# Splitting the heavy layers' weights and activations on VectorE and ScalarE alone, and a denser order of the routing work

## The chip, the cores and the metric

One core of one Trainium2 chip runs the whole program. The metric is the device time of one execution in microseconds (us). A core has five engines that run their own instruction streams and meet at semaphores: TensorE (PE in the rows; its weight loads are PEld), VectorE (DVE), ScalarE (ACT), GpSimd (POOL) and SyncE (SP), which only issues transfers. "q" behind an engine's name is its instruction queue.

## The reference, cut to what matters

A graph attention layer over 4096 tokens of width 512 comes first (it is not touched here). Behind it stands a conditional feed-forward layer:

```
y      = layernorm(x);  light = gelu(rms(y)*gl @ w1l + b1l) @ w2l + b2l          # 512 -> 256 -> 512, every token
s      = y @ routing_token
50 x:    a = eps*log(8) - eps*logsumexp((s+b)/eps);  b = -relu(s+a)              # coordinate descent
chosen = top_k(exp((s+a+b)/eps), 512)
heavy  = gelu(rms(y[chosen])*gh @ w1h + b1h) @ w2h + b2h                         # 512 -> 2048 -> 512, 512 tokens
out    = x + light + scatter(chosen, score * heavy)
```

## The kernel before, in words

All of the change lies in `feed_forward`, the last stage, which begins at about 645 us of the span. Every float32 matrix product is done as three float16 products: each operand is split into a high half (the value rounded to float16) and a low half (the rest), and high x high, high x low and low x high are added in PSUM (`PASSES`).

**The order on TensorE** is written out by hand. Its own loop runs over 416 "products", matmuls of 128x512: 192 of the light first layer (line 1998; 8 groups of 512 tokens, 24 products each), then 32 tiles of 128 tokens with 7 products each (one bias product, line 2010, and six, line 2015). The routing is threaded between these products: after each product `between()` issues whatever has that number. `TOTAL_AT` holds the 50 sums of the coordinate descent (line 1930), `ROUND_AT` the ten rounds of the search for the 512th largest score (line 1934), `PREFIX_AT` the prefix sums, `HOT_AT` the 32 one-hot products that turn chosen positions into token numbers (line 1950), `FOUND_AT` the end of these (line 1955), `TURN_AT` the four transposes of the gathered rows (line 1963). Three of the 50 sums stand behind a wider gap (`PER_GAP`), where ScalarE takes a logarithm and new exponentials. TensorE stops at such a part until its input is there, and the products behind it stop with it.

**VectorE** follows the same numbers by `results(begin, end)`, which issues the evictions (line 1677) of the tiles that TensorE is through with by then. PSUM has two tile buffers (`ps_o`), so tile t cannot start before tile t-2 was evicted. In between VectorE does the descent (line 1693), the low halves of the light hidden layer (`low_hidden`, line 1665), the search, the one-hots (line 1824), the four low pieces of the first quarter of the heavy weight (`low_up(0, k)`, line 1670, in search rounds 2 to 5), and `positions()` (lines 1704 to 1711: eight small instructions on constants and stored positions).

**Routed rows.** Once the token numbers are there (line 1834), GpSimd gathers the 512 chosen rows by four indirect DMAs (line 1618); VectorE takes their statistics (line 1724), 14 small instructions of a reciprocal root, and scales them (line 1840); TensorE transposes them.

**Heavy layers.** The first has 16 chunks c of 128 hidden units, 12 matmuls each (line 2028), into four PSUM buffers; a quarter u of four chunks waits for the low halves of its weight. Per chunk ScalarE computes the gelu (line 1921), VectorE the high half (line 1854) and the low half (line 1856), behind one `low_up`. The second layer's weight comes in four quarters: ScalarE scales a quarter in place (line 1894), copies its high half (line 1896), and GpSimd subtracts to get the low half (line 1627). The second layer is 192 matmuls (line 2037), and each of its four results takes two VectorE instructions (1862, 1865) before GpSimd scatters it (line 1631).

## Time and profile before

| | us |
|---|---|
| median of 3 runs | 898.53 (895.43, 898.53, 903.25) |
| the profiled execution, its own time | 903.86 |
| its span, first to last instruction | 902.1 |
| feed-forward's first matmul | 651.4 |
| heavy first layer, first matmul | 786.8 |
| heavy second layer, first matmul | 852.0 |
| its last result leaves PSUM | 893.6 |

Over the whole span TensorE is busy for 75%, VectorE 65%, ScalarE 51%, GpSimd 50%. These shares are averages over stages with different limits: nothing that lies before 645 us is changed, and the rows below are all from behind it. In a row of matmuls the time of a line overlaps the next, so the number of matmuls in a run of them, and its length, give the time of one.

### The profile page before, as it was taken

The page shows a single profiled execution, that of the slowest core. Times are in us where ns is not written, and L with a number is a line of the kernel's source. Part 1 is how long each engine was busy: PE and PEld are TensorE (multiplying, and loading weights), DVE is VectorE, ACT ScalarE, POOL GpSimd, SP SyncE. Part 2 cuts the span into 40 slices and gives each one's busy share as a digit, 9 for nine tenths or more (in the row PEclk, how much of TensorE's full clock was granted, in tenths as well). Part 3 has the DMA queues.
Part 4 walks back from the last instruction along what each step waited for, and adds up shares of the span by engine and source line. Part 5 has one row for each costly group of instructions (what it writes and reads, how often), then busy time and mean ns, then how long its engine had stood idle before and what let it go on. Part 6 is the DMA issues. An engine that isn't in the chain of part 4 may idle for free. (4 is left out here: it accounts for less than half of the span.)

```text
span 902.1 us, 10476 instructions
## 1 busy us (share of the span) xinstructions
PE 673.7 (75%) x3209; PEld 325.5 (36%) x3209; DVE 590.7 (65%) x1685; ACT 464.5 (51%) x707; POOL 448.9 (50%) x426
## 2 busy tenths in 40 slices
PE   5666666666950567789988899997399888685796
PEld 2423333332420223234434344443154444332342
DVE  4897875888974446688685988754234698666311
ACT  3768697966860224356564677675257700154100
POOL 2254466589517777777666675740100244344000
PEclk9868878978885688899999999998599998797898
DMA  9999999999938656699977787312478476530000
GB/s 339 398 398 397 328 333 395 410 387 411 387 135 244 196 178 178 178 290 320 227 238 260 247 287 241 103 66 82 163 277 292 160 267 203 194 105 0 1 24 23
DMA packets 82821, 211.22 MB, mean 234 GB/s; under 512 B 13124, under 2 KB 14148, under 8 KB 82760
## 3 DMA queue, kind: packets, MB, share of 16 engines
q1 hardware_dynamic: 59784, 139.60, 41.9%
q0 software_dynamic: 22976, 70.90, 25.9%
q8 instruction: 28, 0.46, 0.2%
q14 instruction: 33, 0.27, 0.1%
HBM read 166.85 MB, written 43.61 MB: 233 GB/s over the span
## 5 line engine op out<-in xcount | busy, mean ns | idle before, releaser
L864 POOL DMA_INDIRECT y_src<-qytab,idx x160 | 164.3, 1027 | 56.3 <-issue 46.3
L452 DVE FIND_INDEX8 raw<-ones,adj_sb 128x8 uint32<-128x1032 f32 x128 | 154.5, 1226 | 0.0
L903 PE MATMUL u_bank<-y_src,diag 128*128 128x512 f32 x320 | 146.2, 604 | 4.2 <-ACT diag L965 4.2
L1058 DVE CUSTOM_DVE_ANT_0 dot_junk<-own_src,y_src,rk 128x512 f32<-128x512 f32 x160 | 110.4, 749 | 54.4 <-DMA y_src<-qytab,idx 52.6
L564 ACT ACTIVATE counted_junk<-adj_sb 128x4096 f16<-128x4096 uint32 x32 | 115.9, 3622 | 14.6 <-DMA adj_sb<-in_adj 14.6
L921 PE MATMUL o_bank<-wv,mix_t 128*128 128x512 f16 x384 | 98.7, 412 | 29.3 <-DVE mix_t L1090 29.3
L687 PE MATMUL ps_q<-m_hl,y_t 128*128 128x512 f16 x384 | 104.0, 410 | 12.5 <-ACT q L581 6.6
L1613 POOL DMA_INDIRECT out<-res,tok x32 | 31.8, 995 | 105.1 <-DVE res L1677 102.3
L903 PEld LDWEIGHTS u_bank<-y_src,diag 128*128 128x128 f32 x320 | 59.4, 194 | 68.3 <-issue 67.8
L386 POOL TENSOR_SCALAR y<-xg,mv,rstd 128x512 f32<-128x512 f32 x32 | 66.7, 2085 | 32.2 <-DMA qytab<-y 31.6
L667 PE MATMUL ps_t<-ident,y_rows 128*128 128x128 f16 x256 | 23.9, 248 | 62.1 <-POOL y_rows L391 62.1
L921 PEld LDWEIGHTS o_bank<-wv,mix_t 128*128 128x128 f16 x384 | 37.4, 104 | 82.4 <-DVE mix_t L1090 32.2
L391 POOL TENSOR_TENSOR y_rows<-y,y_rows 128x512 f16<-128x512 f32 x32 | 37.1, 1160 | 46.7 <-ACT y_rows L570 46.6
L2028 PE MATMUL ps_h<-wv,w1h_sb 128*128 128x512 f16 x192 | 46.8, 409 | 16.4 <-DVE w1h_sb L1670 16.3
L1097 DVE CUSTOM_DVE_ANT_0 x<-val,x_tok 128x512 f32<-128x512 f32 x32 | 22.2, 694 | 52.8 <-ACT val L989 49.6
L965 ACT ACTIVATE diag<-ident,z 128x128 f32<-128x128 f32 x160 | 49.9, 389 | 12.4 <-DVE z L1082 12.4
L2015 PE MATMUL ps_o<-w2l_hl,g_hl 128*128 128x512 f16 x192 | 54.3, 398 | 0.0
L575 ACT ACTIVATE y_t<-ps_t 128x1024 f16<-128x1024 f16 x32 | 32.8, 1026 | 39.2 <-PE ps_t L667 39.2
L1998 PE MATMUL ps_h<-res,w1l_hl 128*128 128x512 f16 x192 | 50.6, 393 | 2.9 <-DMA res<-y2ttab 2.8
L878 POOL DMA_INDIRECT nattab<-shares,tok x32 | 32.4, 1012 | 37.7 <-DVE shares L1126 28.6
L851 POOL DMA_INDIRECT own_src<-qytab,tok x32 | 32.5, 1016 | 37.2 <-POOLq L84 15.4
L687 PEld LDWEIGHTS ps_q<-m_hl,y_t 128*128 128x128 f16 x384 | 31.4, 101 | 41.4 <-issue 17.6
(340 smaller groups left out, 1235.7 us busy)
## 6 DMA issues: line engine op xcount, KB each, us to landing
adj_sb<-in_adj SPq DMA_DIRECT2D x32, 2048.0 KB, 12.1
xg<-in_x SPq DMA_DIRECT2D x8, 1024.0 KB, 13.0
qytab<-y SPq DMA_DIRECT2D x32, 256.0 KB, 10.9
qytab<-q SPq DMA_DIRECT2D x32, 256.0 KB, 10.4
x1tab<-x SPq DMA_DIRECT2D x32, 256.0 KB, 4.1
y2ttab<-y_t SPq DMA_DIRECT2D x32, 256.0 KB, 3.6
res<-y2ttab SPq DMA_DIRECT2D x8, 1024.0 KB, 5.9
res<-x1tab SPq DMA_DIRECT2D x8, 1024.0 KB, 6.1
```

The source lines that it names most:

```text
L386: pool.tensor_scalar(y32[:, t % 4], xg[:, g % 2, s], mv[:, g % 2, s, 0:1], rstd[:, g % 2, s:s + 1], ALU.subtract, ALU.mult).then_inc(y_rea ...
L452: last = dve.max_index(raw[:, t // GROUP % 2, t % GROUP, r * FIRST:(r + 1) * FIRST], ones8[:, :], adj_sb[:, t % ADJ, r, :])
L564: act.activation(counted_junk[:, :].rearrange("p (r j) -> p r j", r=SEGS), adj_sb[:, t % ADJ, :, 0:SEG].bitcast(U32), ACT.Sign, accum_out= ...
L687: pe.matmul(ps_q[t % 2][:, :], y_t[:, t % 3, e, c, :], m_hl[:, c, f, :], start=(c == 0 and e + f == 0), stop=False, skip_group_check=True)
L864: pool.indirect_dma_start(out=y_src[:, c % RING, :], out_offset=None, in_=qy_rows, in_offset=bass.IndirectOffsetOnAxis(ap=idx[:, u, n:n + ...
L903: pe.matmul(u_bank[b][:, :], diag[:, (CHUNK0[u] + n) % DIAGS, :], y_src[:, (CHUNK0[u] + n) % RING, :], start=(n == 0), stop=False, skip_gr ...
L921: pe.matmul(o_bank[u % 2][:, :], mix_t[:, u % 2, k, e, :], keep["wv"][:, k, f, :], start=(k == 0 and e + f == 0), stop=False)
L965: ins = act.activation(diag[:, (CHUNK0[u] + n) % DIAGS, :], keep["ident"][:, :], ACT.Copy, scale=z[:, u, n:n + 1])
L1058: dve.tensor_tensor_reduce(out=dot_junk[:, c % JUNK], in0=own_src[:, u % QR, 0], in1=y_src[:, c % RING], scale=1.0, scalar=rk[:, TILES[u], ...
L1998: last = pe.matmul(ps_h[2 * (g % 2) + c][:, :], w1l_sb[:, e, k, c * P:(c + 1) * P], y_in_t[g % 2][:, :, k, f, :], start=(k == 0 and e + f ...
L2015: last = pe.matmul(ps_o[t % 2][:, :], g_hl[:, g, e, c, s * P:(s + 1) * P], w2l_sb[:, f, c, :], start=False, stop=(c == HIDDEN - 1 and e == 1))
L2028: last = pe.matmul(ps_h[c % 4][:, :], w1h_sb[:, k, e, c * P:(c + 1) * P], y_rt_t[:, k, f, :], start=(k == 0 and e + f == 0), stop=(k == KC ...
```

## The change

Numbers of the order: the three gaps go from 23 products to 13, the first search round from 28 products behind the last sum to 20, one-hots from two per product to four, the transposes from 30 products behind `FOUND_AT` (5 apart) to 50 (4 apart). So the last sum moves from product 210 to 180, `FOUND_AT` from 355 to 309, the first transpose from 385 to 359.

VectorE: `positions()` moves into the first gap; `low_up(0, k)` moves from the search rounds to right behind the token numbers; evictions stand between the four statistics. In the heavy first layer the high half of the gelu moves to ScalarE, and the low half of the second weight comes to VectorE in 16 pieces (`low_down(u, i)`, 128x512 each, `DOWN_PIECES` says how many per chunk). ScalarE no longer scales that weight in place, and splits its quarters at chunks 0, 2, 4, 6 (before: 4, 6, 8, 10). ScalarE's last gelus of the light layer now come behind the last exponential. The final results take one VectorE instruction each; base and bias are combined ahead.

```diff
-PER_STEP, PER_GAP = 3, 23
+PER_STEP, PER_GAP = 3, 13
...
-FIRST_ROUND = TOTAL_AT[-1] + 28
+FIRST_ROUND = TOTAL_AT[-1] + 20
 ROUND_AT = [FIRST_ROUND + PER_ROUND * r for r in range(ROUNDS)]
...
-HOT_AT = [FIRST_HOT + t // 2 for t in range(NT)]
+HOT_AT = [FIRST_HOT + t // 4 for t in range(NT)]
 FOUND_AT = HOT_AT[-1] + 1
-TURN_AT = [FOUND_AT + 30 + 5 * b for b in range(ROUTED // P)]
+TURN_AT = [FOUND_AT + 50 + 4 * b for b in range(ROUTED // P)]
...
+DOWN_PIECES = [min(16, max(0, c - 2) + max(0, c - 12)) for c in range(HH // P)] + [16]
...
-                def low_down(u):
-                    pool.wait_ge(down_high, 2 * (u + 1))
-                    pool.tensor_tensor(down_half(u, 1), raw_down[u], down_half(u, 0), ALU.subtract).then_inc(down_low, 1)
...
-                for u in range(KC):
-                    low_down(u)
...
+                def low_down(u, i):
+                    dve.wait_ge(down_high, u + 1)
+                    dve.scalar_tensor_tensor(w2h_sb[:, u, 1, i], res[:, u, i], YS, w2h_sb[:, u, 0, i], ALU.mult, ALU.subtract
+                                             ).then_inc(down_low, 1)
...
                         take_log(turn)
                         recentre(turn + 1)
+                        positions()
...
-                results(TOTAL_AT[-1], TOTAL_AT[-1] + 14)
...
                     if r < HIDDEN:
                         low_hidden(7, r)
-                    elif r - HIDDEN < KC:
-                        low_up(0, r - HIDDEN)
                     results(shown, ROUND_AT[r])
...
-                positions()
                 results(shown, PREFIX_AT)
...
-                results(FOUND_AT, TURN_AT[0] - 16)
+                for k in range(KC):
+                    low_up(0, k)
+                shown = FOUND_AT
                 for b in range(B):
+                    results(shown, FOUND_AT + 14 + 7 * b)
+                    shown = FOUND_AT + 14 + 7 * b
...
                 for c in range(HC):
                     if c < HC - KC:
                         low_up(c // KC + 1, c % KC)
-                    dve.wait_ge(u_act, c + 1)
-                    dve.tensor_scalar(up_hl[:, c, 0, :], up_g32[:, c % 2], YS, None, ALU.mult).then_inc(u_high, 1)
+                    for i in range(DOWN_PIECES[c], DOWN_PIECES[c + 1]):
+                        low_down(i // KC, i % KC)
                     dve.wait_ge(u_high, c + 1)
                     dve.scalar_tensor_tensor(up_hl[:, c, 1, :], up_g32[:, c % 2], YS, up_hl[:, c, 0, :], ALU.mult,
                                              ALU.subtract).then_inc(u_low, 1)
+                pick.step(dve.tensor_scalar(share[:, :], gains[:, :], 1.0 / ZS, None, ALU.mult))
                 dve.wait_ge(base_in, 16 * B)
                 dve.wait_ge(b2_in, 16)
                 for b in range(B):
+                    dve.scalar_tensor_tensor(base[:, b], b2h_row[:, :], gains[:, b:b + 1], base[:, b], ALU.mult, ALU.add
+                                             ).then_inc(base_ready, 1)
+                dve.wait_ge(base_ready, B)
+                for b in range(B):
                     dve.wait_ge(d_full, b + 1)
-                    dve.scalar_tensor_tensor(fin[:, b], ps_h[b][:, :], 1.0 / ZS, b2h_row[:, :], ALU.mult, ALU.add
-                                             ).then_inc(d_read, 1)
-                    dve.wait_ge(d_read, b + 1)
-                    dve.scalar_tensor_tensor(fin[:, b], fin[:, b], gains[:, b:b + 1], base[:, b], ALU.mult, ALU.add
+                    dve.scalar_tensor_tensor(fin[:, b], ps_h[b][:, :], share[:, b:b + 1], base[:, b], ALU.mult, ALU.add
                                              ).then_inc(fin_ready, 1)
 
             @block.scalar
...
 
                 def split_down(u):
                     act.wait_ge(down_in[u], 16)
-                    act.activation(raw_down[u], raw_down[u], ACT.Copy, scale=YS).then_inc(down_high, 1)
-                    act.wait_ge(down_high, 2 * u + 1)
-                    act.activation(down_half(u, 0), raw_down[u], ACT.Copy).then_inc(down_high, 1)
+                    act.activation(down_half(u, 0), raw_down[u], ACT.Copy, scale=YS).then_inc(down_high, 1)
 
                 exps(0)
                 done = 0
...
                         exps(turn + 1)
                 act.wait_ge(final_ready, 1)
                 act.activation(weights[:, 0:NT], args[:, 0:NT], ACT.Exp).then_inc(exp_ready, 1)
+                for j in range(done, NG * HIDDEN):
+                    activate(j // HIDDEN, j % HIDDEN)
+                    if j % HIDDEN == HIDDEN - 1:
+                        halve(j // HIDDEN)
                 for u in range(KC):
                     for k in range(KC):
                         split_up(u, k)
...
                     wait(act, u_low, c - 1)
                     act.activation(up_g32[:, c % 2], ps_h[c % 4][:, :], ACT.Gelu, bias=b1h_sb[:, c:c + 1], scale=1.0 / ZS
                                    ).then_inc(u_act, 1)
-                    if 4 <= c < 4 + 2 * KC and c % 2 == 0:
-                        split_down(c // 2 - 2)
+                    act.wait_ge(u_act, c + 1)
+                    act.activation(up_hl[:, c, 0, :], up_g32[:, c % 2], ACT.Copy, scale=YS).then_inc(u_high, 1)
+                    if c < 2 * KC and c % 2 == 0:
+                        split_down(c // 2)
 
             @block.tensor
             def _(pe):
...
                     last.then_inc(u_full, 1)
                 pe.wait_ge(u_low, HC)
                 pe.wait_ge(u_act, HC)
-                pe.wait_ge(down_low, KC)
+                pe.wait_ge(down_low, KC * KC)
                 for b in range(B):
                     for c in range(HC):
                         for e, f in PASSES:
```

Three places of the order carry the prediction, all in VectorE's queue, since TensorE waits for VectorE there. The first is the first gap of the descent (`log_a`, `logits`, `centre`, `args` lead to the next exponentials on ScalarE, `junk` is a step of the descent, which TensorE's next sum waits for). Before:

```order
L1698 TENSOR_SCALAR log_a<-log_a 128x1
L1699 TENSOR_SCALAR logits<-log_a,centre 128x1
L1685 TENSOR_SCALAR centre<-logits,s_top 128x1
L1686 TENSOR_SCALAR args<-logits,centre 128x33
L1687 TENSOR_SCALAR args<-args 128x33
L1693 TENSOR_SCALAR junk,part_sum<-weights 128x32
```

Now:

```order
L1687 TENSOR_SCALAR args<-logits,centre 128x33
L1688 TENSOR_SCALAR args<-args 128x33
L1705 CAST slots<-w2h_sb 128x512
L1706 CAST facts<-p_i 128x32
L1707 CAST facts<-t_i 128x32
L1708 CAST pos_i<-nat 128x32
L1709 TENSOR_SCALAR pos_part<-pos_i 128x32
L1710 TENSOR_SCALAR pos_part<-pos_i 128x32
L1711 CAST facts<-pos_part 128x32
L1712 CAST facts<-pos_part 128x32
L1694 TENSOR_SCALAR junk,part_sum<-weights 128x32
```

The eight instructions of `positions()` now stand ahead of the first step of the next segment; on TensorE 13 matmuls of the light layer stand beside this chain where there were 23.

The second is VectorE's queue behind the token numbers (`res` is an eviction, `stats_r` and `mv_r` the statistics of a gathered block, `w1h_sb` a piece of the heavy weight's low half). Before:

```order
L1834 CAST token<-token_f 128x4
L1677 SCALAR_TENSOR_TENSOR res<-ps_o,res 128x512 x2
L1724 BN_STATS stats_r<-w2h_sb 128x6
L1725 BN_AGGR mv_r<-stats_r 128x2
L1724 BN_STATS stats_r<-w2h_sb 128x6
L1725 BN_AGGR mv_r<-stats_r 128x2
```

Now:

```order
L1832 CAST token<-token_f 128x4
L1666 SCALAR_TENSOR_TENSOR w1h_sb<-raw_up,gain_h,w1h_sb 128x512 x4
L1678 SCALAR_TENSOR_TENSOR res<-ps_o,res 128x512 x2
L1725 BN_STATS stats_r<-w2h_sb 128x6
L1726 BN_AGGR mv_r<-stats_r 128x2
L1678 SCALAR_TENSOR_TENSOR res<-ps_o,res 128x512
L1725 BN_STATS stats_r<-w2h_sb 128x6
```

Four weight pieces came in ahead of everything else, and one eviction between each two statistics.

The third is VectorE's queue in the heavy first layer (`g_hl` is the activations' halves, `w1h_sb` the next quarter's low half, `w2h_sb` the second weight's). Before, the last transposed rows (`wv`), the last evictions and one chunk:

```order
L1847 TENSOR_TENSOR wv<-ps_h,wv 128x4x128 x2
L1677 SCALAR_TENSOR_TENSOR res<-ps_o,res 128x512 x3
L1670 SCALAR_TENSOR_TENSOR w1h_sb<-raw_up,gain_h,w1h_sb 128x512
L1854 TENSOR_SCALAR g_hl<-raw_up 128x512
L1856 SCALAR_TENSOR_TENSOR g_hl<-raw_up,g_hl 128x512
```

Now, the last evictions and chunks 0 to 2:

```order
L1678 SCALAR_TENSOR_TENSOR res<-ps_o,res 128x512 x7
L1666 SCALAR_TENSOR_TENSOR w1h_sb<-raw_up,gain_h,w1h_sb 128x512
L1857 SCALAR_TENSOR_TENSOR g_hl<-raw_up,g_hl 128x512
L1666 SCALAR_TENSOR_TENSOR w1h_sb<-raw_up,gain_h,w1h_sb 128x512
L1857 SCALAR_TENSOR_TENSOR g_hl<-raw_up,g_hl 128x512
L1666 SCALAR_TENSOR_TENSOR w1h_sb<-raw_up,gain_h,w1h_sb 128x512
L1671 SCALAR_TENSOR_TENSOR w2h_sb<-res,w2h_sb 128x512
L1857 SCALAR_TENSOR_TENSOR g_hl<-raw_up,g_hl 128x512
```

Seven evictions stand behind the last transposed rows where there were three. The high half left the queue, and from chunk 2 on a piece of the second weight took its place; no instruction of GpSimd's computing stands beside them any more.

## Rows read from the trace of the kernel before

**Rows 1.** Stages: length; PE, PEld, DVE, ACT, POOL busy us; PEclk; DMA share; GB/s:
```profile
651.40:709.00 57.60, 55.57 (x309) 31.48 (x309) 22.83 (x129) 34.46 (x42) 1.00 (x1) 0.95 0.80 274
709.00:759.10 50.10, 41.76 (x302) 21.36 (x302) 46.57 (x158) 11.49 (x19) 21.07 (x22) 0.94 0.66 220
759.10:774.30 15.20, 6.13 (x28) 2.56 (x26) 10.47 (x36) 0.00 (x0) 6.69 (x7) 0.84 0.57 190
774.30:786.80 12.50, 12.38 (x51) 6.54 (x52) 5.92 (x9) 3.67 (x5) 4.83 (x6) 0.76 0.40 142
786.80:852.00 65.20, 46.86 (x194) 19.67 (x193) 40.71 (x45) 25.61 (x24) 23.32 (x10) 0.84 0.14 50
```

**Rows 2.** TensorE's timeline, heavy layers (start, length, operation, idle before and releaser):
```profile
786.81 21.10 PE L2028 MATMUL ps_h<-wv,w1h_sb 128*128 128x512 f16 x96
816.07 13.07 PE L2028 MATMUL ps_h<-wv,w1h_sb 128*128 128x512 f16 x48 [8.17 <-DVE w1h_sb L1670]
...
851.97 41.61 PE L2037 MATMUL ps_h<-w2h_sb,g_hl 128*128 128x512 f16 x192 [1.97 <-DVE g_hl L1856]
```

**Rows 3.** VectorE's and GpSimd's timelines, heavy first layer (columns as in rows 2):
```profile
800.89 0.43 DVE L1854 TENSOR_SCALAR g_hl<-raw_up 128x512 f16<-128x512 f32 x1 [0.99 <-ACT raw_up L1921]
805.21 3.83 DVE L1854 TENSOR_SCALAR g_hl<-raw_up 128x512 f16<-128x512 f32 x1 [2.50 <-ACT raw_up L1921]
...
804.69 4.08 POOL L1627 TENSOR_TENSOR w2h_sb<-res,w2h_sb 128x2048 f16<-128x2048 f32 x1 [7.89 <-ACT w2h_sb L1896]
```

**Rows 4.** Groups by line, feed-forward (count | busy us, mean ns | idle before):
```profile
L1921 ACT ACTIVATE raw_up<-ps_h,b1h_sb 128x512 f32<-128x512 f32 x16 | 11.0, 685 | 39.8 <-PE ps_h L2028 39.6
L1917 ACT ACTIVATE wv<-ps_h 128x512 f16<-128x512 f32 x4 | 2.4, 597 | 60.0 <-PE ps_h L1963 60.0
L1896 ACT ACTIVATE w2h_sb<-res 128x2048 f16<-128x2048 f32 x4 | 7.6, 1910 | 0.1
L1856 DVE SCALAR_TENSOR_TENSOR g_hl<-raw_up,g_hl 128x512 f16<-128x512 f32 x16 | 11.1, 693 | 0.6
L1670 DVE SCALAR_TENSOR_TENSOR w1h_sb<-raw_up,gain_h,w1h_sb 128x512 f16<-128x512 f32 x16 | 11.9, 746 | 0.0
L1677 DVE SCALAR_TENSOR_TENSOR res<-ps_o,res 128x512 f32<-128x512 f32 x32 | 21.5, 685 | 2.6 <-PE ps_o L2015 2.5
L1724 DVE BATCH_NORM_STATS2 stats_r<-w2h_sb 128x6 f32<-128x512 f32 x4 | 2.8, 695 | 2.5 <-DMA w2h_sb<-x1tab,spot_i 2.5
L1865 DVE SCALAR_TENSOR_TENSOR raw_up<-raw_up,gains_r,light_g 128x512 f32<-128x512 f32 x4 | 3.0, 752 | 0.1
L1873 ACT ACT_TABLE_LOAD x4 | 5.1, 1283 | 0.1
L1613 POOL DMA_INDIRECT out<-res,tok x32 | 31.8, 995 | 105.1 <-DVE res L1677 102.3 <-issue 2.7
```

**Rows 5.** VectorE's timeline, second gap of the descent, and `positions()` from first to last:
```profile
676.84 0.25 DVE L1693 TENSOR_SCALAR_CACHE_REDUCE junk<-weights,ps_a 128x32 f32<-128x32 f32 x1 [0.53 <-PE ps_a L1930]
680.48 0.24 DVE L1693 TENSOR_SCALAR_CACHE_REDUCE junk<-weights 128x32 f32<-128x32 f32 x1
...
744.15 0.28 DVE L1704 CAST slots<-w2h_sb 128x512 f16<-128x512 int16 x1
745.12 0.21 DVE L1711 CAST facts<-pos_part 128x32 f16<-128x32 int32 x1
```

**Rows 6.** TensorE's timeline, a wait for a load, the last one-hot product, the transposes' wait:
```profile
698.02 0.82 PE L1998 MATMUL ps_h<-res,w1l_hl 128*128 128x512 f16 x3 [1.09 <-DMA res<-y2ttab]
759.09 0.21 PE L1955 MATMUL ps_n<-zeros,ones 128*128 128x1 f16 x1
774.35 0.61 PE L2010 MATMUL ps_o<-b2w,c 128*128 128x512 f16 x1 [9.12 <-DVE res L1677]
```

**Rows 7.** GpSimd's and VectorE's timelines, one search round:
```profile
725.33 0.96 POOL L1613 DMA_INDIRECT out<-res,tok  x1 [0.30 <-issue]
725.85 0.75 DVE L1670 SCALAR_TENSOR_TENSOR w1h_sb<-raw_up,gain_h,w1h_sb 128x512 f16<-128x512 f32 x1
```

More of the change, by code:

```diff
@@ L1521, in feed_forward @@
         token_f, token, gains = sb("token_f", [P, B], F32), sb("token", [P, B], I32), sb("gains_r", [P, B], F32)
+        share = sb("share_r", [P, B], F32)
         stats_r, mv_r = sb("stats_r", [P, B, 6], F32), sb("mv_r", [P, B, 2], F32)
@@ L1553, in feed_forward @@
             "base_in", "r_full", "r_high", "r_low", "u_full", "u_act", "u_high", "u_low")
-        d_full, d_read, fin_ready, fin_out = sems("d_full", "d_read", "fin_ready", "fin_out")
+        d_full, base_ready, fin_ready, fin_out = sems("d_full", "base_ready", "fin_ready", "fin_out")
         def up_half(u, k, half):
@@ L1780, in _ @@
                 find.step(dve.memset(threshold[:, :], 0))
-                shown = TOTAL_AT[-1] + 14
+                shown = TOTAL_AT[-1]
                 for r in range(ROUNDS):
@@ L1841, in _ @@
                                       ALU.mult).then_inc(y_rt_ready, 1)
-                shown = TURN_AT[0] - 16
                 for b in range(B):
```

## The prediction, as it was put on record before the run

> **What bounds the kernel now.** I read the table of stages first, then TensorE's timeline where its share falls, then the engine that each wait names. In the table [rows 1] the stages behind 651 us are to be compared by which engine fills them: TensorE fills the first (55.6 of 57.6 us), VectorE the second (46.6 of 50.1), nobody the third (6.1 on TensorE, 10.5 on VectorE, of 15.2). The heavy first layer takes 65.2 us for 192 matmuls. What it should take stands in the layer behind it: 192 matmuls of the same shape in 41.61 us, 0.217 us each [rows 2]. The difference is a wait of 8.17 us for the low half of the next weight quarter, which comes twice, 1.97 us at the end, and a lower clock behind each long wait: 48 matmuls take 13.07 us instead of 10.4, twice 2.7 us too much; the granted clock of the stage is 0.84 [rows 1, 2]. Sum: 41.6 + 16.3 + 2.0 + 5.4 = 65.3.
>
> Why is the low half late? VectorE's high-half instruction takes 0.43 us, but 3.83 us where GpSimd's 4.08 us subtraction runs beside it: it ends 0.27 us behind that one [rows 3]. There are four subtractions, and by the same timeline four long instructions (two per wait). So these layers wait for GpSimd, by way of VectorE.
>
> **Heavy first layer.** Removed: GpSimd's four subtractions, 16 high halves on VectorE, ScalarE's four scalings in place. Added on ScalarE per chunk: a copy of 128x512. No such copy from SBUF with this output is in the trace; the nearest is the copy of a transposed block, 0.60 us [rows 4], and the gelu of that size with 0.69 is the upper end. I take 0.60. Does each engine keep up with TensorE's 12 x 0.217 = 2.60 us per chunk? ScalarE: two chunks hold two gelus, two copies and one quarter's split, 2 x (0.69 + 0.60) + 1.91 = 4.5 us against 5.2 [rows 4]. VectorE: one weight piece (0.75), one piece of the second weight (same instruction and size, I take 0.75; 0.69 is the lower end), one low half (0.69) = 2.2 us against 2.6 [rows 4]; in chunks 12 to 14 two pieces and no weight piece, the same sum. So TensorE sets the pace.
>
> What stays: the last weight piece of each quarter stands behind the low half of chunk 2, 6 or 10: gelu 0.69 + copy 0.60 + low half 0.69 + piece 0.75 = 2.7 us behind that chunk, and TensorE needs it after its next chunk, 2.6 us. With the hand-overs I count 0.4 us three times, 1.2 us. At the end the second layer waits 0.69 + 0.60 + 0.69 + 0.1 = 2.1 us. The stage becomes 41.6 + 1.2 + 2.1 = 44.9 us: **-20.3 us**, if the clock stays up, which it did across the wait of 1.97 us [rows 2]. The bounds: no waits, -21.5; a weight piece late by a full instruction more each time and half of the clock loss left, -14.
>
> **Routing, up to the last one-hot.** The last sum of the descent comes 30 products earlier, 30 x 0.217 = 6.5 us. Against it stands the chain through each gap: in the second one from a step's start at 676.84 to the next segment's at 680.48, 3.6 us [rows 5], while TensorE has 13 x 0.217 = 2.8 us of products; with the sum itself 0.5 us is left to wait. The first gap has a shorter chain, but gets `positions()`, 744.15 to 745.33, 1.2 us [rows 5]; it lands at the same 0.5. Three gaps cost 1.5 us. They also give the loads time that TensorE waits for today, 1.09 us at 698.02 and about as much once more [rows 6]. I net them to zero, bounds +1.5 and -1.5.
>
> From the last sum (709.0) to the last one-hot product (759.09) VectorE is busy 46.6 of 50.1 us [rows 1, 6], so what leaves its queue leaves the path: four weight pieces, 4 x 0.67 (0.75 less the overlap with the next); `positions()`, 1.2; and evictions: tiles 2 to 22 before, 0 to 15 now, 5 fewer at 0.6 (0.685 less overlap) [rows 4]. That is 2.7 + 1.2 + 3.0 = **-6.9 us**; -3 if only the evictions count.
>
> **From there to the heavy layers.** Before: 27.7 us (759.1 to 786.8) for 61 products. In it TensorE waits 9.12 us for an eviction that stands behind the gathered rows' statistics [rows 6], and restarts at 774.35, 15.25 us behind the last one-hot. The change moves 46 products, 10.0 us, behind this point to fill that wait. But VectorE's queue there grows by four pieces (2.7 us) and three evictions (1.8), of which its idle time takes 2.5 us for the gathers and about 1.3 for TensorE, half of what evictions wait for it in all [rows 4]; so the eviction that frees TensorE comes at about 15.9 us. By then 44 of the 107 products are done (9.5 us), so some 6 us of waiting stay, in two parts: behind the weight pieces, and behind the roots. The rest is 63 x 0.217 = 13.7 us and 16 transposes, 1.8: together 31.4 us. The clock: from 774.3 to 786.8 it is 0.76, and 9.4 us of work take 12.5 [rows 1]. It fell across waits of 8 and 9 us and not across one of 2 [rows 2, 6]; the new waits lie between, so I take half of the 3.1 us: 32.9 us, bounds 31.4 and 34.5. That is **+5.2 us** against 27.7.
>
> The four weight pieces now run while GpSimd issues the four gathers. If they held the issues up, the rows would come later by up to their length, 2.7 us. In the search an issue ran from 725.33 to 726.29 beside such a piece at 725.85 and took 0.96 us, where the mean of all 32 is 0.995 [rows 4, 7]: no delay, so I take 0 and keep 2.7 as a rival. The Trainium skill, "SBUF — State Buffer", section "Who interferes with whom", speaks against the change here: a VectorE instruction with two SBUF inputs contends with a GpSimd instruction that reads SBUF, which would give the 2.7 us if issuing a gather is such an instruction; the row does not bear that out.
>
> **The end.** Each final result takes one VectorE instruction instead of two; only the last one's is uncovered: **-0.75 us** [rows 4]. The combination of bias and base is hidden by the 41.6 us of matmuls.
>
> ScalarE's last light gelus now need one table load more, 1.28 us [rows 4], between the last exponential and the first search round, where VectorE waits for their halves; I price it at 0 to +1.4 us and keep it in the bounds, since the chain to the first count got shorter by two evictions at the same place.
>
> **Sum.** -6.5 - 6.9 + 5.2 = -8.2 up to the heavy layers, -20.3 in the first, -0.75 at the end: -29.2 us. The profiled execution took 903.86 us, so it becomes 874.7; it lies 5.3 us above the median of the runs, 898.53, which becomes **869.3; I say 870**.
>
> **Rivals.** (1) The earlier part gives nothing: the waits only move into the gaps and behind the last one-hot, where VectorE sits waiting for rows with finished tiles behind it. For it: 46 products moved and 6 us of waiting left. Then -21: 877. (2) The heavy layer becomes a chain of hand-overs: per chunk gelu, copy, piece, low half, weight piece in line, 0.69 + 0.60 + 0.75 + 0.69 + 0.75 = 3.5 us; 16 x 3.5 = 56 + 2, so -7 there, -15 in all: 883. Against it: VectorE's pieces do not wait for the chunk's gelu. (3) The weight pieces hold up the gathers, +2.7: 873. (4) The change doesn't do what it says: if the long VectorE instructions had another cause than GpSimd, the new pieces would be as long, 4 x 3.4 us, and half of the heavy gain would go: 882. Against it: the ends agree to 0.3 us [rows 3]. (5) Slower: the clock stays at 1.2 GHz through the heavy first layer, kept there by the small waits. A matmul then takes twice 0.217 us, 192 of them 83.3, the stage 86.6 (+21.4), with -8.9 from the rest: 911. It decides the sign once 135 of the 192 run so (29.2 / 0.217). Against it: 96 matmuls in 21.10 us directly behind a stretch at 0.76 [rows 1, 2].
>
> **Numbers.** Forecast 0.70; (1) 0.13, (2) 0.07, (3) 0.05, (4) 0.03, (5) 0.02. The forecast's own bounds are 863 to 877; the runs before scatter by 4 us to each side. 863 to 882 holds (1), (3), most of (4), and the forecast. One per cent, 9 us, is about what can be told from no change: only (5) fails that, and some allowance for what I did not see: faster 0.94, same 0.04, slower 0.02.
>
> **What would show it.** Right: no wait above 1 us inside the heavy first layer and its length near 45 us; no VectorE instruction of 3 us there; the last sum near 51 us and the last one-hot near 94 us behind the first matmul; two waits of 2 to 4 us behind it. Wrong: ScalarE filling the heavy stage, a granted clock below 0.9 there, or the stage before it as long as today's 135 us.

## The result, and the profile after

| | before | after |
|---|---|---|
| median of the runs, us | 900.89 (4 runs, 895.43 to 904.73) | 879.0 (4 runs, 876.4 to 879.12) |
| profiled execution, its own time | 903.86 | 879.01 |
| its span | 902.1 | 877.3 |

The ratio is 0.9735, 95% interval 0.9702 to 0.9768: faster by 2.65%. The forecast was 870 with a range of 863 to 882; the time lies in the range, 9 us above the forecast. Profile against profile, 29.2 us were forecast and 24.85 measured, so 4.4 us have to be found. The rest of the 9 us is the base: the forecast took the profiled execution to lie 5.3 us above the median, as it did before (898.53, moved to 900.89 by one more run), and the profiled execution of the changed kernel lies on its median.

The table of stages of the changed kernel, cut at the same events as [rows 1], except that the fourth line ends 2.3 us ahead of the heavy first layer (length; PE, PEld, DVE, ACT, POOL busy us; PEclk; DMA share; GB/s):

```profile
652.00:702.90 50.90, 48.27 (x278) 27.97 (x279) 22.81 (x135) 32.21 (x39) 0.00 (x0) 0.96 0.80 276
702.90:745.90 43.00, 38.93 (x285) 20.27 (x285) 39.25 (x141) 15.23 (x24) 16.24 (x16) 0.94 0.63 205
745.90:764.00 18.10, 10.95 (x46) 4.33 (x44) 14.52 (x43) 0.00 (x0) 8.94 (x9) 0.95 0.77 253
764.00:778.80 14.80, 14.73 (x69) 7.65 (x70) 7.73 (x13) 2.39 (x4) 7.67 (x8) 0.88 0.55 199
778.80:826.00 47.20, 44.47 (x204) 19.48 (x202) 30.22 (x47) 27.82 (x36) 7.11 (x7) 1.00 0.27 91
826.00:828.00 2.00, 1.84 (x5) 0.72 (x6) 1.97 (x5) 0.00 (x0) 0.00 (x0) 0.57 0.03 8
...
830.00:832.00 2.00, 2.00 (x11) 0.91 (x10) 0.00 (x0) 0.00 (x0) 0.00 (x0) 1.00 0.00 0
```

The first two lines are what was forecast: last sum 50.9 us behind the first matmul, last one-hot 93.9 (forecast 51 and 94). The third is a stage in which TensorE still works only 11 of 18 us. The fifth is the heavy first layer, with the 2.3 us ahead of it, at a granted clock of 1.00, where the layer had 0.84. The last two lines are a surprise: the second heavy layer starts at a clock of 0.57 (the slice left out reads 0.57 too), and has 1.00 only from 830 us on.

TensorE's timeline of the same kernel (start, length, operation, idle before and releaser): the last one-hot product, the three waits behind it, and the heavy layers:

```profile
745.90 0.21 PE L1962 MATMUL ps_n<-zeros,ones 128*128 128x1 f16 x1
...
750.39 0.39 PE L2017 MATMUL ps_o<-b2w,c 128*128 128x512 f16 x1 [1.43 <-DVE res L1678]
755.18 0.38 PE L2017 MATMUL ps_o<-b2w,c 128*128 128x512 f16 x1 [1.59 <-DVE res L1678]
764.07 0.39 PE L2017 MATMUL ps_o<-b2w,c 128*128 128x512 f16 x1 [4.20 <-DVE res L1678]
...
781.14 10.52 PE L2035 MATMUL ps_h<-wv,w1h_sb 128*128 128x512 f16 x48
791.91 10.53 PE L2035 MATMUL ps_h<-wv,w1h_sb 128*128 128x512 f16 x48 [0.24 <-DVE w1h_sb L1666]
802.68 10.54 PE L2035 MATMUL ps_h<-wv,w1h_sb 128*128 128x512 f16 x48 [0.24 <-DVE w1h_sb L1666]
813.46 10.54 PE L2035 MATMUL ps_h<-wv,w1h_sb 128*128 128x512 f16 x48 [0.24 <-DVE w1h_sb L1666]
826.16 43.30 PE L2044 MATMUL ps_h<-w2h_sb,g_hl 128*128 128x512 f16 x192 [2.17 <-DVE g_hl L1857]
```

The heavy first layer answers to [rows 2]: the two waits of 8.17 us are gone, four quarters of 10.5 us stand in their place with 0.24 us between them, and with the end wait the layer takes 45.0 us (781.14 to 826.16) where it took 65.2. The second layer takes 43.30 instead of 41.61. VectorE's and ScalarE's timelines have no long instruction in the first layer; a piece of the second weight and a high half:

```profile
791.76 0.69 DVE L1671 SCALAR_TENSOR_TENSOR w2h_sb<-res,w2h_sb 128x512 f16<-128x512 f32 x1
```

```profile
784.65 0.63 ACT L1929 ACTIVATE g_hl<-raw_up 128x512 f16<-128x512 f32 x1
```

The row at 764.07 is what answers to the wait of 9.12 us [rows 6]: TensorE is free again 18.2 us behind the last one-hot, forecast 15.9.

Why that late? VectorE's timeline of the changed kernel behind the token numbers, then the gathers on GpSimd's, and the load on SyncE's queue:

```profile
747.00 2.73 DVE L1666 SCALAR_TENSOR_TENSOR w1h_sb<-raw_up,gain_h,w1h_sb 128x512 f16<-128x512 f32 x4
749.64 1.28 DVE L1678 SCALAR_TENSOR_TENSOR res<-ps_o,res 128x512 f32<-128x512 f32 x2
753.53 0.69 DVE L1725 BATCH_NORM_STATS2 stats_r<-w2h_sb 128x6 f32<-128x512 f32 x1 [2.60 <-DMA w2h_sb<-x1tab,spot_i]
```

```profile
747.36 1.25 POOL L1620 DMA_INDIRECT w2h_sb<-x1tab,spot_i  x1 [1.90 <-DVE token L1832]
```

```profile
747.23 0.37 SPq L1579 DMA_DIRECT2D res<-x1tab  x1
```

The four weight pieces and two evictions that were to cover the gathers do so for 3.9 us, and then VectorE still waits 2.60 us for the first block. SyncE issues the last 1 MB load of residual rows 0.13 us ahead of the first gather. Before, that load was issued at 743.4 and the gathers at 760.5, so the two never met. The routing came forward, and the load, which waits for the store of an earlier tile, did not. The load and the gathers in the list of DMA issues from 747 to 754 us of the changed kernel (queue, count, KB each, median us from issue to landing):

```profile
res<-x1tab SPq DMA_DIRECT2D x1, 1024.0 KB, 5.6
w2h_sb<-x1tab,spot_i POOLq DMA_INDIRECT x4, 5.0
```

Before, the four gathers landed 3.6 us (median) behind their issue. Two causes are thus to be tried, the load and (for the second layer) the clock, and one claim of the forecast, that GpSimd's subtraction is what held VectorE.

### The profile page after: what moved, and what is told of

The parts are those of the page before. It is cut to its first block and busy times, and to the rows that moved or that the text cites. A ratio compares the mean times of both kernels' runs of the same rounds, so it can differ in the third digit from the quotient of the medians.

```text
span 877.3 us, 10487 instructions
## 1 busy us (share of the span) xinstructions
PE 672.3 (77%) x3209; PEld 324.2 (37%) x3209; DVE 575.4 (66%) x1686; ACT 467.0 (53%) x719; POOL 432.8 (49%) x422
## 5 line engine op out<-in xcount | busy, mean ns | idle before, releaser
L2022 PE MATMUL ps_o<-w2l_hl,g_hl 128*128 128x512 f16 x192 | 51.9, 394 | 0.0
L687 PEld LDWEIGHTS ps_q<-m_hl,y_t 128*128 128x128 f16 x384 | 31.5, 101 | 41.1 <-issue 17.2
L994 ACT ACTIVATE square_junk<-x,mean_neg 128x512 f32<-128x512 f32 x32 | 23.0, 720 | 43.6 <-DVE mean_neg L1100 43.4
## 6 DMA issues: line engine op xcount, KB each, us to landing
xg<-in_x SPq DMA_DIRECT2D x8, 1024.0 KB, 13.4
```

What stands on the lines that cost most here:

```text
L687: pe.matmul(ps_q[t % 2][:, :], y_t[:, t % 3, e, c, :], m_hl[:, c, f, :], start=(c == 0 and e + f == 0), stop=False, skip_group_check=True)
L2022: last = pe.matmul(ps_o[t % 2][:, :], g_hl[:, g, e, c, s * P:(s + 1) * P], w2l_sb[:, f, c, :], start=False, stop=(c == HIDDEN - 1 and e == 1))
```

## The experiments

The runs came in three groups, each beside its own runs of the kernel before. The ratio is to those. Behind it stand, from the profiled execution, the time from the first matmul of the feed-forward to the heavy first layer, and the two heavy layers' times, each up to the next's first or its own last matmul.

| kernel | median us | ratio (95%) | to heavy | first | second |
|---|---|---|---|---|---|
| before | | 1 | 135.4 | 65.2 | 41.6 |
| changed | 879.0 | 0.9735 (0.9702 to 0.9768) | 129.1 | 45.0 | 43.3 |
| heavy_only | 882.57 | 0.9751 (0.9726 to 0.9777) | 133.8 | 45.0 | 41.6 |
| spacing_only | 900.14 | 0.9958 (0.9928 to 0.9988) | 128.8 | 64.9 | 41.6 |
| low_on_dve | 883.95 | 0.9787 (0.9761 to 0.9814) | 133.1 | 44.2 | 41.6 |
| high_on_act | 898.22 | 0.9930 (0.9914 to 0.9947) | 132.6 | 57.9 | 43.3 |
| late_x1 | 876.22 | 0.9684 (0.9652 to 0.9716) | 128.0 | 45.0 | 43.3 |
| pieces_later | 882.40 | 0.9752 (0.9719 to 0.9785) | 132.4 | 45.0 | 43.3 |
| fill | 878.49 | 0.9722 (0.9691 to 0.9753) | 128.2 | 45.0 | 41.6 |
| high_back | 877.20 | 0.9710 (0.9678 to 0.9742) | 128.7 | 44.2 | 41.6 |
| best | 875.53 | 0.9681 (0.9649 to 0.9712) | 126.1 | 44.2 | 43.3 |
| best_fill | 875.75 | 0.9679 (0.9648 to 0.9710) | 125.4 | 44.2 | 43.3 |
| pool_reads | 887.58 (one run) | | 129.2 | 59.4 | 41.6 |
| pool_writes | 878.31 (one run) | | 128.7 | 45.0 | 41.6 |

**heavy_only: the heavy layers' part alone.** The changed kernel with the order of the routing as before:

```diff
-PER_STEP, PER_GAP = 3, 13
+PER_STEP, PER_GAP = 3, 23
-FIRST_ROUND = TOTAL_AT[-1] + 20
+FIRST_ROUND = TOTAL_AT[-1] + 28
-HOT_AT = [FIRST_HOT + t // 4 for t in range(NT)]
+HOT_AT = [FIRST_HOT + t // 2 for t in range(NT)]
-TURN_AT = [FOUND_AT + 50 + 4 * b for b in range(ROUTED // P)]
+TURN_AT = [FOUND_AT + 30 + 5 * b for b in range(ROUTED // P)]
```

(and `positions()`, `low_up(0, k)`, the evictions and the last gelus back in their old places).

> The kernel before with the heavy layers' part of the change alone (low halves of the second weight on VectorE, high halves on ScalarE, one final instruction); the order of the routing as before. My theory: the parts are separate, the heavy first layer takes 45 us instead of 65 and begins 135.4 us behind the first matmul as before, so about 900.9 - 20 - 0.7 = 880, up to 2 us more if the second layer starts at the lower clock. Rival: the stalls of the heavy layer depend on when it begins, and part of the gain comes only with the denser routing: then 885 or more.

Measured 0.9751, some 22.5 us of 904.84. The layer takes 45.0 us with three waits of 0.24. Here the second layer ran at full clock behind the same end wait of 2.17 us:

```profile
831.51 41.62 PE L2040 MATMUL ps_h<-w2h_sb,g_hl 128*128 128x512 f16 x192 [2.17 <-DVE g_hl L1857]
```

**spacing_only: the order of the routing alone**, that is, the kernel before with the four lines above as the change has them, and the moves that go with them.

> The kernel before with the numbers of the order and the moves of the routing alone; GpSimd still subtracts and VectorE still makes the high halves. My theory: the heavy layers begin 129 us behind the first matmul instead of 135.4, and then take the same 65 us: about 900.9 - 6 = 895. Rival (it gives nothing by itself): 900 to 902, the heavy layers beginning at 135.

Measured 0.9958 (0.9928 to 0.9988): 1 to 6.5 us faster, by the profile 6.6 up to the heavy layers. The forecast had 8.2 for this part. The gathers land late here too (4.2 to 5.9 us behind their issue, median 4.7; TensorE's longest wait behind them is 4.21), so this loss belongs to the routing's order and not to the heavy layers. The product of the two ratios, 0.9710, agrees with the 0.9735 of both within their intervals: nothing here speaks against the parts adding. Most of the gain is the heavy layers'; that the routing's order adds to it in the runs is shown by spacing_only alone, since the intervals of heavy_only and of the changed kernel overlap.

**high_on_act: only the high half goes to ScalarE**, on the kernel before; GpSimd goes on subtracting.

```diff
-                    dve.wait_ge(u_act, c + 1)
-                    dve.tensor_scalar(up_hl[:, c, 0, :], up_g32[:, c % 2], YS, None, ALU.mult).then_inc(u_high, 1)
...
+                    act.wait_ge(u_act, c + 1)
+                    act.activation(up_hl[:, c, 0, :], up_g32[:, c % 2], ACT.Copy, scale=YS).then_inc(u_high, 1)
```

> The kernel before with only the high half moved from VectorE to ScalarE; GpSimd still subtracts, and ScalarE still takes two passes over each quarter. My theory (only an instruction of the kind of the high half is held by a GpSimd subtraction, those with two inputs in SBUF are not): no VectorE instruction in the heavy first layer takes over 1 us; ScalarE becomes the slowest where it splits, 2 x 1.3 + 3.8 = 6.4 us per two chunks against 5.2, four times, so the layer takes 48 to 51 us; total about 885 to 888. Rival (any VectorE instruction with two inputs in SBUF is held while GpSimd reads SBUF, as the Trainium skill, 'SBUF — State Buffer', section 'Who interferes with whom', states): low halves or weight pieces of 3 to 4 us remain, at least one per subtraction, and the layer takes 55 us or more.

The rival won. VectorE's and GpSimd's timelines of this kernel:

```profile
801.81 0.69 DVE L1854 SCALAR_TENSOR_TENSOR g_hl<-raw_up,g_hl 128x512 f16<-128x512 f32 x1 [1.65 <-ACT g_hl L1922]
...
806.79 3.44 DVE L1854 SCALAR_TENSOR_TENSOR g_hl<-raw_up,g_hl 128x512 f16<-128x512 f32 x1 [3.63 <-ACT g_hl L1922]
...
813.01 3.62 DVE L1854 SCALAR_TENSOR_TENSOR g_hl<-raw_up,g_hl 128x512 f16<-128x512 f32 x1 [0.85 <-ACT g_hl L1922]
```

```profile
805.61 4.08 POOL L1627 TENSOR_TENSOR w2h_sb<-res,w2h_sb 128x2048 f16<-128x2048 f32 x1 [8.55 <-ACT w2h_sb L1894]
811.82 4.26 POOL L1627 TENSOR_TENSOR w2h_sb<-res,w2h_sb 128x2048 f16<-128x2048 f32 x1 [2.13 <-ACT w2h_sb L1894]
```

With the high half out of the way, the low half, which takes 0.69 us undisturbed, takes 3.44 to 3.62, and each time it ends half a microsecond behind the subtraction (806.79 + 3.44 = 810.23, 805.61 + 4.08 = 809.69). So not the high half in particular is held, as I had taken from [rows 3], but the instruction that VectorE has beside the subtraction. The layer still has waits of 4.05 and 3.78 us and takes 57.9. Not all of this is GpSimd's: in front of the instruction at 806.79 VectorE sat idle for 3.63 us, waiting for ScalarE, which had just taken its two passes over a quarter (1.90 and 1.91 us). By an estimate from these rows the hold is 3.44 - 0.69 = 2.75 us of the 4.05, and the other 1.3 us are ScalarE's.

**low_on_dve: heavy_only, with the high half back on VectorE**, so that VectorE keeps its high halves and GpSimd's subtraction is gone. ScalarE's scaling in place is gone as well; this run does not separate the two.

```diff
+                    dve.wait_ge(u_act, c + 1)
+                    dve.tensor_scalar(up_hl[:, c, 0, :], up_g32[:, c % 2], YS, None, ALU.mult).then_inc(u_high, 1)
...
-                    act.wait_ge(u_act, c + 1)
-                    act.activation(up_hl[:, c, 0, :], up_g32[:, c % 2], ACT.Copy, scale=YS).then_inc(u_high, 1)
```

> As heavy_only, but the high half of the activations stays on VectorE (0.43 us), so that only GpSimd's subtraction is gone. My theory (VectorE's two-byte high half is held for as long as a GpSimd subtraction runs, and nothing else is wrong with it): the high half takes 0.43 us in all 16 chunks, VectorE has 2.3 to 2.4 us of work per chunk of 2.6, the heavy first layer takes 45 to 47 us, total within 2 us of heavy_only. Rival (VectorE has too much work, and it was the move of the high half to ScalarE that freed it): VectorE fills the layer, 52 us or more.

The whole gain of the layer is there, and the three small waits are gone as well:

```profile
784.31 42.25 PE L2031 MATMUL ps_h<-wv,w1h_sb 128*128 128x512 f16 x192
828.52 41.61 PE L2040 MATMUL ps_h<-w2h_sb,g_hl 128*128 128x512 f16 x192 [1.97 <-DVE g_hl L1859]
```

In the runs it is at 0.9787 a little above heavy_only's 0.9751; the profile has 0.8 us in its favour in the layer, the medians 1.4 us against it, and nothing can be told between the two. What was needed is that GpSimd stops subtracting; where the high half is computed does not matter. How much ScalarE's scaling in place had cost can be estimated from the kernel before: of each wait of 8.17 us the two held high halves (at 805.21 and 810.35, 3.83 and 4.28 us instead of 0.43) account for 7.25, which leaves about 0.9 us.

**pool_reads and pool_writes: GpSimd's work put back without its result.** The changed kernel, with work on a spare part of SBUF behind GpSimd's last gathers; no instruction of another engine waits for it.

```diff
+                idle = g32[:, 0:2].rearrange("p a c t -> p (a c t)")
+                for n in range(4):
+                    pool.tensor_tensor(idle, idle, idle, ALU.subtract).then_inc(base_read, 1)
+                    pool.wait_ge(base_read, n + 1)
```

pool_writes has instead eight times `pool.memset(idle, 0.0)`.

> The changed kernel with four subtractions of 128x2048 f32 on GpSimd behind its gathers of the heavy layers, on a spare part of SBUF that nothing else uses then: no instruction waits for them, and they order nothing. My theory: GpSimd's reading of two SBUF inputs is by itself what held VectorE's instructions with two SBUF inputs in high_on_act, so the low halves (0.43 to 0.61 us undisturbed) that fall beside one of the four take 3 to 4 us each and the first heavy layer is 3 to 12 us longer than 45.0, with waits of 1 to 4 us inside. Rival: in high_on_act it was the wait for GpSimd's result that held them, and GpSimd's work beside them costs nothing: 45.0 us, low halves under 1 us.

> The changed kernel with eight fills of 128x2048 f32 on GpSimd in the same place, which write and read nothing. My theory: a fill with one operand in SBUF holds nothing on VectorE: low halves under 1 us beside it, layer 45.0 us. Rival: any GpSimd instruction on SBUF holds VectorE's instructions with two SBUF inputs as long as it lasts: low halves of 2 to 4 us, and a longer layer.

GpSimd's and VectorE's timelines of pool_reads, and TensorE's row behind them:

```profile
789.83 15.64 POOL L1654 TENSOR_TENSOR light_g<-light_g 128x2048 f32<-128x2048 f32 x4
```

```profile
789.41 4.58 DVE L1862 SCALAR_TENSOR_TENSOR g_hl<-raw_up,g_hl 128x512 f16<-128x512 f32 x1 [1.08 <-ACT g_hl L1934]
793.92 4.08 DVE L1671 SCALAR_TENSOR_TENSOR w1h_sb<-raw_up,gain_h,w1h_sb 128x512 f16<-128x512 f32 x1
797.93 4.08 DVE L1676 SCALAR_TENSOR_TENSOR w2h_sb<-res,w2h_sb 128x512 f16<-128x512 f32 x1
801.93 4.08 DVE L1862 SCALAR_TENSOR_TENSOR g_hl<-raw_up,g_hl 128x512 f16<-128x512 f32 x1
805.94 0.74 DVE L1671 SCALAR_TENSOR_TENSOR w1h_sb<-raw_up,gain_h,w1h_sb 128x512 f16<-128x512 f32 x1
```

```profile
810.47 13.01 PE L2040 MATMUL ps_h<-wv,w1h_sb 128*128 128x512 f16 x48 [12.14 <-DVE w1h_sb L1671]
```

Four subtractions, four VectorE instructions of 4.1 to 4.6 us, of three different lines; the fifth, when GpSimd is done, has its 0.74 again. In this trace the two engines take turns: one instruction of VectorE for each one of GpSimd. TensorE waits 12.14 us, in one piece where I had expected waits of 1 to 4 us, and runs the next quarter in 13.01 instead of 10.5; the layer takes 59.4 us, 14.4 more than in the changed kernel, above the 12 that I had put as the upper end, which left the clock out. The same place in pool_writes, GpSimd's row first:

```profile
794.92 14.86 POOL L1654 MEMSET light_g<- 128x2048 f32 x8
```

```profile
797.09 0.69 DVE L1862 SCALAR_TENSOR_TENSOR g_hl<-raw_up,g_hl 128x512 f16<-128x512 f32 x1 [0.60 <-ACT g_hl L1934]
797.70 0.75 DVE L1671 SCALAR_TENSOR_TENSOR w1h_sb<-raw_up,gain_h,w1h_sb 128x512 f16<-128x512 f32 x1
798.36 0.68 DVE L1676 SCALAR_TENSOR_TENSOR w2h_sb<-res,w2h_sb 128x512 f16<-128x512 f32 x1
```

Nothing is held beside 14.86 us of fills (no VectorE instruction there takes over 0.75 us), and the layer takes 45.0. A subtraction, which reads SBUF, holds VectorE; a fill, which only writes, does not (one profile each); and no result has to be waited for. The Trainium skill, "SBUF — State Buffer", section "Who interferes with whom", says just this: a VectorE instruction with two SBUF inputs contends with a GpSimd instruction that reads SBUF, not with one that only writes it. The two runs agree with it, 4.08 us against 0.69.

**late_x1: the last 1 MB load waits for the gathers.**

```diff
                     wait(sp, res_out[g % SLOTS], 16 * GROUP * (g // SLOTS))
+                    if g == NG - 1:
+                        sp.wait_ge(rows_in[B - 1], 16)
                     sp.dma_start(res[:, g % SLOTS], x1_groups[g]).then_inc(x1_in[g % SLOTS], 16)
```

> The changed kernel, with the last 1 MB load of residual rows (which was issued 0.1 us before the first gather) held until the four gathers have landed. My theory (the gathers land late because they share the DMA engines with this load): from issue to landing they take 3.3 to 3.8 us as in the kernel before, not 4.6 to 6.1; VectorE waits under 0.6 us for the first block instead of 2.6, and the long wait of TensorE ends about 16 us behind the last one-hot instead of 18.2. Total -2 us against the changed kernel, 0.9735 becoming about 0.971. Rival (the four weight pieces hold up the issues of the gathers): the gathers land as late as in the changed kernel, total unchanged.

The gathers in the list of DMA issues of this kernel from 747 to 754 us, and TensorE's waits behind the last one-hot:

```profile
w2h_sb<-x1tab,spot_i POOLq DMA_INDIRECT x4, 3.6
```

```profile
746.23 0.21 PE L1964 MATMUL ps_n<-zeros,ones 128*128 128x1 f16 x1
...
750.71 0.39 PE L2019 MATMUL ps_o<-b2w,c 128*128 128x512 f16 x1 [0.41 <-DVE res L1680]
762.40 0.61 PE L2019 MATMUL ps_o<-b2w,c 128*128 128x512 f16 x1 [3.96 <-DVE res L1680]
```

The gathers land in 3.6 us again, VectorE no longer waits for the first block, TensorE's wait of 1.59 us is gone, and TensorE is free 16.2 us behind the last one-hot, close to the forecast's 15.9. The ratio is 0.9684 against 0.9735, with intervals that overlap a little. That the load delays the gathers is shown: in the seven profiles with the denser order and the load left beside them their median is 4.0 to 5.2 us, in the seven others (the order before, or the load held) 3.4 to 3.6. From the last one-hot to the heavy layers it still takes 34.0 us (changed kernel 35.2), since 0.7 us is given back behind the wait: the first matmul there takes 0.61 us instead of 0.39, the granted clock having fallen sooner.

**pieces_later: the four weight pieces behind the gathers.** They move from ahead of the statistics to behind the scaling of the rows:

```diff
-                for k in range(KC):
-                    low_up(0, k)
                 shown = FOUND_AT
...
+                for k in range(KC):
+                    low_up(0, k)
```

> The changed kernel, with the four weight pieces moved from ahead of the statistics to behind the scaling of the routed rows. My theory (the load is what delays the gathers): they still take 4.6 us or more to land, the first of TensorE's three waits (1.4 us, for an eviction behind the pieces) goes, but the long one stays and the pieces now stand in front of evictions behind it, so total within 2 us of the changed kernel. Rival (the pieces hold up the issues): the first issue takes 0.96 us instead of 1.25, the gathers land in 3.3 to 3.8 us, total -2 us.

The gathers still land late (median 5.2 us), the first of the three waits goes, and the other two grow (2.60 and 5.79 us). In the profile the heavy layers begin 3.3 us later than in the changed kernel; the ratios, 0.9752 against 0.9735, do not tell the two apart. The pieces do lengthen the first gather's issue, but by a quarter of a microsecond; GpSimd's row here, to be set beside the one at 747.36 above:

```profile
746.47 0.99 POOL L1620 DMA_INDIRECT w2h_sb<-x1tab,spot_i  x1 [1.90 <-DVE token L1832]
```

**fill: eight matmuls of no use between the heavy layers**, to keep TensorE busy through the wait of 2.17 us:

```diff
+                for _ in range(8):
+                    pe.matmul(ps_o[0][:, :], keep["c64"][:, :], keep["b2w"][:, :], start=True, stop=True)
```

> The changed kernel, with eight matmuls of 128x512 added that write a free PSUM bank and are read by nobody, between the heavy layers: 1.7 us of work inside TensorE's wait of 2.17 us. My theory (the second layer's 1.7 us too much is the lower clock behind this wait): the wait shrinks to 0.4 us, the layer takes 41.6 us with the granted clock at 1.00 in every execution, total 0 to -1.7 us. Rival (the clock falls for another reason, or the wait has nothing to do with it): 43.3 us again, total unchanged.

```profile
825.38 1.89 PE L2039 MATMUL ps_o<-b2w,c 128*128 128x512 f16 x8
827.71 41.61 PE L2046 MATMUL ps_h<-w2h_sb,g_hl 128*128 128x512 f16 x192 [0.44 <-DVE g_hl L1857]
```

The second layer runs at full clock. In the runs, 0.9722 against 0.9735, nothing can be told.

**high_back: the changed kernel with the high half on VectorE** (the edit of low_on_dve).

> The changed kernel with the high half of the activations back on VectorE, GpSimd still computing nothing. My theory: the chain from a chunk to its low half is 0.2 us shorter (0.43 instead of 0.63), so the three waits of 0.24 us in the first layer go and the one behind it is 1.97 instead of 2.17 us, which did not lower the clock in any run so far: -1 us, up to -2.7 where the clock stays up. Rival (VectorE has too little room with it, or its high halves hold up GpSimd's issues of the base rows): waits of 0.5 us and more in the first layer, total +1 us or more.

0.9710 against 0.9735, too little to tell; in the profile the layer takes 44.2 us and the second runs at full clock behind a wait of 1.97 us.

**best: late_x1 and high_back together. best_fill: best with fourteen matmuls of no use more**, inside TensorE's longest wait. That wait is for an eviction, which stands in VectorE's queue behind the statistics, the roots and the scaling of all four gathered blocks, and not for the third block, as the expectation has it:

```diff
+                    if t == (TURN_AT[0] - FIRST_LAYER) // BACK:
+                        pe.wait_ge(gelu_ready, NG * HIDDEN)
+                        for _ in range(14):
+                            pe.matmul(ps_h[3][:, :], keep["c64"][:, :], keep["b2w"][:, :], start=True, stop=True)
```

> The changed kernel with two of its losses taken out: the last 1 MB load of residual rows waits for the last gather, and the high half goes back to VectorE. My theory: the three gathers land 3.5 to 3.7 us after their issue as in late_x1, the first heavy layer has no wait inside it and ends with 1.97 us instead of 2.17, and the second layer runs 41.6 instead of 43.3. From late_x1's 0.968 of the time before that is -0.2 -0.6 (two waits of 0.24 and the shorter end wait) -1.7 (clock), about 2.5 us: 0.966, some 872 to 874 us. Rival: the two gains don't add, because a later start of the load is paid for at the start of the heavy layers: 876 or more (0.970).

> The kernel best with fourteen matmuls of no use (they write a PSUM bank that the first heavy layer overwrites) ahead of the wait for the third gathered block. My theory: they lie inside the wait of some 4 us that stands there, keep the granted clock at 1.00 behind it, and take back the part of 764 to 771 us that the changed kernel ran at 0.50 (1.6 us by its rows): heavy start 1 to 1.6 us sooner than in best. Rival: TensorE is not what the end of this stretch waits for (evictions and the copy of the third block are), so nothing comes of it: the same time as best within 1 us.

best is at 0.9681 no faster than late_x1 in the runs (875.53 and 876.22 us). My reason for the last term was wrong. I had read from high_back that the clock holds across 1.97 us and falls across 2.17. In best it fell across 1.97:

```profile
780.67 42.24 PE L2037 MATMUL ps_h<-wv,w1h_sb 128*128 128x512 f16 x192
824.88 43.30 PE L2046 MATMUL ps_h<-w2h_sb,g_hl 128*128 128x512 f16 x192 [1.97 <-DVE g_hl L1861]
```

In best_fill the wait for the evictions shrinks to 0.93 us and the matmuls behind it take 0.38 us at once:

```profile
761.46 3.19 PE L2021 MATMUL ps_h<-b2w,c 128*128 128x512 f16 x14
765.58 0.39 PE L2023 MATMUL ps_o<-b2w,c 128*128 128x512 f16 x1 [0.93 <-DVE res L1680]
```

From the last one-hot to the heavy layers best takes 33.2 us and best_fill 31.5: from the end of the long wait to the heavy layer the granted clock is 0.90 in best and 1.00 in best_fill, and the clock's part of this stretch is 1.7 us, close to the 1.6 that I had put on it. The medians (875.53 and 875.75) do not show it; best_fill's last one-hot came 1.0 us later, 93.9 us behind the first matmul instead of 92.9, and these stretches scatter by as much from profile to profile.

## Why the prediction was right, and where it was off

- **Heavy first layer, -20.3:** 65.2 to 45.0 us, -20.2. Three small waits of 0.24 (0.4 forecast), an end wait of 2.17 (2.1), ScalarE's copy 0.63 (0.60), VectorE's second-weight pieces 0.69 (0.75). Two readings were loose and cost little: the trace does have a copy of that size from SBUF to float16 (line 1890, 0.707 us alone), and the second quarter behind a long wait took 12.70 us, so that the clock cost 2.3 us there and not 2.7. The cause, that these layers wait for GpSimd by way of VectorE, is shown from both sides: low_on_dve takes the subtraction away and has the gain, pool_reads puts reading back and loses it. A small part, about 0.9 us of each wait of 8.17 by the estimate above, may have been ScalarE's. What I left open is which VectorE instructions are held: the high half, with one SBUF input, in the kernel before, and three with two SBUF inputs in high_on_act and pool_reads. So moving the high half alone brought only 0.7%.
- **Up to the last one-hot, -13.4:** 107.7 to 93.9, -13.8, and each half is within 0.2 us of its term. In the first half that is partly luck. I netted gaps and loads to zero, and they cost 0.7 us: the waits in the gaps are 0.39, 0.38 and 0.36 us against the 0.5 that I counted, but the waits for loads fell only from 1.93 to 1.49. About 1 us came back from something that I did not count: the stretch began at a granted clock of 0.50 for 6 us before, and for under 4 us in the changed kernel. The table load that I kept in the bounds shows as a wait of VectorE of 0.74 us for the last halves.
- **Last one-hot to heavy layers, forecast 32.9, measured 35.2:** this is the step that was mis-sized, and it lies beyond my bound of 34.5. TensorE has three waits there, of 1.43, 1.59 and 4.20 us, and not the two of 2 to 4 us that were to show the forecast right. I costed VectorE's queue and GpSimd's, and not SyncE's: a 1 MB load that before was issued 17 us ahead of the gathers now meets them, and they land in 5.0 us instead of 3.6, the first of them in 6.1. Without the load (late_x1, best) the stretch takes 34.0 and 33.2 us, and without the clock's loss (best_fill) 31.5, which is my lower bound of 31.4.
- **Second heavy layer, unchanged in the forecast:** it took 1.7 us longer, at a clock of 0.57 for its first 4 us. I had argued from [rows 2] that a wait of 2 us costs no clock. That holds in some executions only (below).
- **The end, -0.75,** fits: one instruction of 0.752 us each. In front of the feed-forward the profile lost 0.6 us, which no part of the change touches.

Summed (front, one-hots, the stretch behind them, first heavy layer, second): 0.6 - 0.4 + 2.3 + 0.1 + 1.7 = 4.3 of the 4.4 us.

The rivals: (1), an earlier part that gives nothing, did not happen; it gave 6.3 us in the profile and 1 to 6.5 in spacing_only. (2) and (5) did not happen: no chain of hand-overs, clock 1.00 in the layer. (3) came in another shape: gathers late by 1.4 us in the median, but by a transfer and not by the weight pieces, which cost 0.26 us of one issue. (4) did not happen either: the new pieces take 0.69 us, and pool_reads shows the long instructions to be GpSimd's doing.

## What to carry to other kernels

When a stretch of work is moved forward, list the transfers on every queue that it now passes, those of engines that the change does not touch too: a large load issued together with four gathers made them land 1.4 us later. A long instruction on VectorE beside a GpSimd subtraction is cured by taking GpSimd's reads away; moving the held instruction away leaves the next one to be held (high_on_act: 57.9 us, where 45.0 could be had). In one profile dummy matmuls kept the clock up across a wait of 4 us, but a gain of 1 to 2 us was not to be seen in the medians of six runs of a kernel that scatters by 4.

## What had not been expected of the hardware

- Beside a GpSimd subtraction of 128x2048 (3.9 to 4.5 us) a VectorE instruction of 128x512, which takes 0.43 to 0.75 us otherwise, ends 0.3 to 0.6 us behind the subtraction and takes 3.4 to 4.6 us. Four subtractions in a row held four VectorE instructions, one each. GpSimd's fills of the same size hold nothing.
- Whether TensorE's clock falls across a wait of 2 us between two dense layers varies. Profiles in which the second heavy layer took 43.3 us, the granted clock having fallen: four of seven behind a wait of 2.17 us (the changed kernel, high_on_act, late_x1 and pieces_later had it; heavy_only, pool_reads and pool_writes had not), two of six behind one of 1.97 us. What decides it stays open. So fill, one profile, does not show that its matmuls caused the full clock. Behind the longer wait ahead of the transposes (3.96 to 4.35 us) it is another matter: all eight profiles with such a wait have matmuls at 0.6 us behind it, and best_fill, one profile, where the wait is filled, has none.
- Gathers of 128 rows land 3.4 to 3.6 us behind their issue (the medians of seven profiles), and 4.0 to 5.2 us where a 1 MB load was issued in the microsecond ahead of the first (seven others).
